# Whole transfers for the first inputs, a float16 context sum, and low halves on GpSimd, in a two-layer convolution and expert kernel

## What was changed

- `toep` is one transfer of both halves, and each x tile for the convolution (`xc`) is one transfer; ScalarE's queue issues the conditioning tile before tile 0 of x.
- The context was 8 float32 matmuls for half of the batches, twice. Now VectorE forms the product tile of conditioning and context weights, it is split into float16 halves, and two matmuls with ones sum it over the partitions, ahead of the last two warm-up matmuls.
- The low halves of steps 0 and 1 (`al`), and three of the four low halves of x tiles 0 and 1, are made on GpSimd, ahead of its DMA issues and constants; the high half of the first x part moves to VectorE.
- `act32` has two buffers. The mixed bias is one float16 matmul over 128 rows, with two splits ahead of it, in place of one float32 matmul.

```diff
+        cprod = aggb
+        cprodh = sb("cprodh", [P, NB, CH], F16)
+        cprodl = sb("cprodl", [P, NB, CH], F16)
...
-        act32 = sb("act32", [P, KT, P])
+        act32 = sb("act32", [P, 2, KT, P])
...
-        def low_there(t, e):
-
-            return (s_xl_pool, e + 1) if t == 1 else (s_xl, 2 * (t - (t > 1)) + e + 1)
+        def low_done(n):
+
+            return (s_low_pool, 2 * n + 2) if n < 2 else (s_low, 2 * (n - 2) + 2)
...
-            def load_band(b):
-
-                sp.dma_start(toep[:, PH * b:PH * (b + 1), :], bass.AP(conv_w.tensor, conv_w.offset + PH * b * CH, [
-                    [conv_w.shape[1] * CH, CG], [CH, PH], [1, PH * CH]])).then_inc(s_toep[b], 16)
-
-            load_band(0)
-            load_band(1)
-            load_conv(1, 0)
-            load_conv(1, 1)
+            def load_band():
+
+                sp.dma_start(toep[:, :, :], bass.AP(conv_w.tensor, conv_w.offset, [
+                    [conv_w.shape[1] * CH, CG], [CH, PH], [1, 2 * PH * CH]])).then_inc(s_toep, 16)
+
+            load_band()
+            load_conv(1)
...
         def _(pool):
-            for e in range(2):
-                pool.wait_ge(s_xh, 2 + e + 1)
-                nc.gpsimd.tensor_tensor(xp[:, 1, e * GROUPS:(e + 1) * GROUPS, 1, 0:BLK],
-                                        xc[:, 1, e * GROUPS:(e + 1) * GROUPS, :],
-                                        xp[:, 1, e * GROUPS:(e + 1) * GROUPS, 0, 0:BLK], ALU.subtract)\
-                    .then_inc(s_xl_pool, 1)
+            def split_x(t, e):
+                pool.wait_ge(s_xh[t][e], 1)
+                g0 = e * GROUPS
+                nc.gpsimd.tensor_tensor(xp[:, t % 2, g0:g0 + GROUPS, 1, 0:BLK], xc[:, t % 2, g0:g0 + GROUPS, :],
+                                        xp[:, t % 2, g0:g0 + GROUPS, 0, 0:BLK], ALU.subtract)\
+                    .then_inc(s_xl[t][e], 1)
+
+            def input_low(n, h):
+                pool.wait_ge(s_high, 2 * n + h + 1)
+                nc.gpsimd.tensor_tensor(half_of(al[:, n % 2], n, h), half_of(act32[:, n % 2], n, h),
+                                        half_of(ah[:, n % 2], n, h), ALU.subtract).then_inc(s_low_pool, 1)
+
+            nc.gpsimd.memset(onesh[:, :], 1.0).then_inc(s_ones, 1)
+            nc.gpsimd.memset(wbs[:, :, :], 0.0).then_inc(s_wbs0, 1)
+            split_x(0, 0)
+            split_x(0, 1)
+            split_x(1, 1)
+            input_low(0, 0)
+            input_low(0, 1)
+            input_low(1, 0)
+            input_low(1, 1)
...
+                                     scale=1.0 / S_AGG).then_inc(s_mlp_act, 1)
...
+            def bias_high():
+                act.wait_ge(s_mlp_dve, 7)
+                act.wait_ge(s_wbs0, 1)
+                nc.scalar.activation(wbs[0:NK, :, :], wbk[:, :, :], ACT.Copy).then_inc(s_wbh, 1)
+
+            def context_high():
+                act.wait_ge(s_cprod, 1)
+                nc.scalar.activation(cprodh[:, :, :], cprod[:, :, :], ACT.Copy).then_inc(s_cprodh, 1)
+
             def band_high(b):
-                act.wait_ge(s_toep[b], 16)
+                act.wait_ge(s_toep, 16)
                 nc.scalar.activation(band[:, 0, PH * b:PH * (b + 1), :], toep[:, PH * b:PH * (b + 1), :], ACT.Copy,
                                      scale=S_CONV).then_inc(s_band_h, 1)
 
-            load_conv(0, 0)
             act.dma_start(cond[:, :], cond_t).then_inc(s_cond, 16)
-            load_conv(0, 1)
+            act.dma_start(xc[:, 0, :, :], x_conv[0, :, :, :]).then_inc(s_xc[0], 16)
+            context_high()
             band_high(0)
-            split_x(0, 0)
             band_high(1)
             split_x(0, 1)
             split_x(1, 0)
+            split_x(1, 1)
             high(0, (0,))
-            split_x(1, 1)
+            split_high(0)
             high(0, (1,))
-            split_high(0)
             split_high(1)
-            high(1, (0,))
+            high(1)
             split_high(2)
-            high(1, (1,))
             for p in range(3, 7):
...
-                    dve.wait_ge(s_ctx, 1 if t < TILES // 2 else 2)
+                    dve.wait_ge(s_ctx, 1)
                 elif t == 0:
                     dve.wait_ge(s_mlp_act, 5)
-                if n >= 1:
-                    dve.wait_ge(s_high, 2 * n)
-                    dve.wait_ge(s_low, 2 * n)
+                if n >= 2:
+                    dve.wait_ge(s_high, 2 * (n - 1))
+                    dve.wait_ge(*low_done(n - 2))
...
+            def bias_low():
+                dve.wait_ge(s_wbh, 1)
+                nc.vector.tensor_tensor(wbs[32:32 + NK, :, :], wbk[:, :, :], wbs[0:NK, :, :], ALU.subtract)\
+                    .then_inc(s_wbl, 1)
...
+            def context_product():
+
+                dve.wait_ge(s_cond, 16)
+                nc.vector.scalar_tensor_tensor(
+                    out=cprod[:, :, :], in0=cwt.unsqueeze(1).broadcast_to([CD, NB, CH]), scalar=S_CONV,
+                    in1=embt.unsqueeze(2).broadcast_to([CD, NB, CH]), op0=ALU.mult, op1=ALU.mult)\
+                    .then_inc(s_cprod, 1)
+
             def side_bias():
 
                 dve.wait_ge(s_cond, 16)
                 nc.vector.tensor_scalar(fsc[:, :], fside, S_CONV, None, ALU.mult).then_inc(s_fsc, 1)
 
-            def context(half):
-
-                own = slice(half * NB // 2, (half + 1) * NB // 2)
-                dve.wait_ge(s_ctx_mm, half + 1)
+            def context_low():
+
+                dve.wait_ge(s_cprodh, 1)
+                nc.vector.tensor_tensor(cprodl[:, :, :], cprod[:, :, :], cprodh[:, :, :], ALU.subtract)\
+                    .then_inc(s_cprodl, 1)
+
+            def context():
+
+                dve.wait_ge(s_ctx_mm, 1)
                 dve.wait_ge(s_fsc, 1)
-                nc.vector.scalar_tensor_tensor(
-                    out=ctxb[:, own, :], in0=acc[1][:, half * HALF:half * HALF + NB * CH].rearrange("p (b o) -> p b o", b=NB)[:, own, :],
-                    scalar=S_CONV, in1=fsc[:, :].unsqueeze(1).broadcast_to([P, NB // 2, CH]), op0=ALU.mult, op1=ALU.add)\
+                nc.vector.tensor_tensor(ctxb[:, :, :], acc[1][:, 0:NB * CH].rearrange("p (b o) -> p b o", b=NB),
+                                        fsc[:, :].unsqueeze(1).broadcast_to([P, NB, CH]), ALU.add)\
                     .then_inc(s_ctx, 1)
 
             nc.vector.memset(warm, 0.0).then_inc(s_warm, 1)
+            context_product()
             side_bias()
+            context_low()
+            dve.wait_ge(s_xc[0], 16)
+            nc.vector.tensor_copy(xp[:, 0, 0:GROUPS, 0, 0:BLK], xc[:, 0, 0:GROUPS, :]).then_inc(s_xh[0][0], 1)
             band_low(0)
-            split_x(0, 0)
             band_low(1)
-            split_x(0, 1)
-            context(0)
-            lift(0)
-            input_low(0)
-            context(1)
+            context()
+            lift(0, (0,))
+            split_x(1, 0)
+            lift(0, (1,))
             split_low(0)
-            lift(1, (0,))
+            lift(1)
             split_low(1)
-            lift(1, (1,))
             split_low(2)
-            input_low(1, (0,))
             split_low(3)
-            input_low(1, (1,))
             for p in range(4, 8):
...
-            def context(half):
-
-                pe.wait_ge(s_cond, 16)
-                for b in range(half * NB // 2, (half + 1) * NB // 2):
-                    m = nc.tensor.matmul(acc[1][:, half * HALF + b * CH:half * HALF + (b + 1) * CH], embt[:, b:b + 1].broadcast_to([CD, P]), cwt,
-                                         start=True, stop=True)
+            def context():
+
+                pe.wait_ge(s_ones, 1)
+                for i, (part, there) in enumerate(((cprodh, s_cprodh), (cprodl, s_cprodl))):
+                    pe.wait_ge(there, 1)
+                    m = nc.tensor.matmul(acc[1][:, 0:NB * CH], onesh[:, :], part[:, :, :].rearrange("p b o -> p (b o)"),
+                                         start=(i == 0), stop=(i == 1))
                 m.then_inc(s_ctx_mm, 1)
...
-                pe.wait_ge(s_ones, 1)
-                pe.wait_ge(s_mlp_dve, 7)
+                pe.wait_ge(s_wbh, 1)
+                pe.wait_ge(s_wbl, 1)
                 pe.wait_ge(s_lift, 2 * 3)
-                nc.tensor.matmul(mix[:, 0:NB * CH], ones[:, :], wbk[:, :, :].rearrange("k b o -> k (b o)"),
+                nc.tensor.matmul(mix[:, 0:NB * CH], onesh[:, :], wbs[:, :, :].rearrange("k b o -> k (b o)"),
                                  start=True, stop=True).then_inc(s_mlp_mm, 1)
 
             def weights_there(p):
@@ -931,17 +974,17 @@
                 for _ in range(count):
                     nc.tensor.matmul(mix[:, 0:HALF], warm[:, 0:P], warm, start=True, stop=True)
 
-            warm_up(13)
-            context(0)
+            warm_up(11)
+            context()
+            warm_up(2)
             conv(0)
-            context(1)
             conv(1)
 
-            for n, k, i in ((0, 0, 0), (0, 0, 2), (0, 0, 1), (0, 1, 0), (0, 1, 2), (0, 1, 1), (0, 2, 0), (0, 2, 2)):
```

(93 more changed lines are left out.)

## The computation

```python
# layer 0: grouped convolution over 1024 positions (9 taps, 4 groups), plus a context for each batch and channel
out = lax.conv_general_dilated(x, weight, (1,), [(4, 4)], feature_group_count=4)
c0 = out + (c @ c_weight.T)[:, :, None] + bias[None, :, None]
x = x + c0 @ W_base.T + b_base + routed_lora(c0)       # 8 experts, rank 16, the best 2
# layer 1: 64x64 channel matrices mixed for each batch by an attention over 8 kernels, plus a mixed bias
att = softmax(mlp(c)); agg_w = einsum('bk,koi->boi', att, weight); agg_b = att @ bias_k
c1 = einsum('boi,bih->boh', agg_w, x) + agg_b[:, :, None]
x = x + c1 @ W_base.T + b_base + gated_lora(c1)
```

## The kernel as it stood

| measure | value |
|---|---|
| time before, median of 3 | 143.0 us (142.53 to 143.12) |
| the profiled execution: its span on the slowest core (core 4) | 140.9 us |
| spans of the 8 cores in it | 136.6 to 140.9 us |
| mean granted TensorE clock, core 4, core 7 (span 136.6 us) | 0.976, 1.000 |
| TensorE (matmul) busy | 133.7 us, 95% of the span |
| VectorE, ScalarE, GpSimd busy | 88.1, 49.7, 19.6 us |
| granted clock on core 4 in 7 to 10, 10 to 14, 14 to 18, 18 to 22 us | 0.94, 0.50, 0.69, 1.00 |
| data moved | 22.21 MB, mean 158 GB/s |
| data rate on core 4 in 7 to 10, 10 to 14, 14 to 18 us | 269, 315, 326 GB/s |

### Profiler output for the unedited kernel

The page is one execution under the profiler, slowest core; times in us unless marked ns, Lnnn a source line. Parts: engine busy times, 40 slices in busy tenths (PEclk is TensorE's granted clock), DMA queues, the critical chain, the costliest instruction groups (busy, mean ns, idle before and its releaser), DMA issues.

```text
span 140.9 us, 2478 instructions; the slowest of 8 cores (136.6 to 140.9 us)
## 1 busy us (share of the span) xinstructions
PE 133.7 (95%) x988; PEld 79.5 (56%) x988; DVE 88.1 (62%) x179; ACT 49.7 (35%) x83; POOL 19.6 (14%) x33
## 2 busy tenths in 40 slices
PE   6917999999999999999999999999999999999993
PEld 2417985555657463754646455646464646464562
DVE  0405499967788798995798679674852453335021
ACT  3305479877323814430390860401230012101000
POOL 0003588900002002020200120200020000000000
PEclk9985699999999999999999999999999999999999
DMA  4899978999999999808570247362116120003022
GB/s 122 192 271 322 325 271 214 265 302 295 282 364 309 309 296 309 187 2 151 165 133 5 55 94 152 29 121 98 55 19 130 51 105 0 0 4 145 0 79 74
DMA packets 7499, 22.21 MB, mean 158 GB/s; under 512 B 928, under 2 KB 1312, under 8 KB 7488
## 3 DMA queue, kind: packets, MB, share of 16 engines
q1 hardware_dynamic: 5760, 17.12, 37.7%
q0 software_dynamic: 1296, 4.33, 16.5%
q10 hardware_dynamic: 432, 0.60, 2.0%
HBM read 19.96 MB, written 2.10 MB: 157 GB/s over the span
## 4 chain that ended last, share of the span: by engine, by line
PE 90%; DMA 7%; SPq 0%; ACT 0%; DVE 0%; issue 0%
PE acc L803 59%; PE mix L859 9%; PE gat L797 8%; PE acc L827 7%; DMA toep<-conv_w_dram 7%; PE mix L876 4%; PE mix L921 1%; PE acc L887 1%; PE gat L837 1%; SPq L266 0%; ACT band L440 0%; PE gat L912 0%; DVE res L636 0%; PE mix L905 0%; PE gat L914 0%
## 5 line engine op out<-in xcount | busy, mean ns | idle before, releaser
L803 PE MATMUL acc<-w,ah 128*128 128x512 f16 (+2 forms) x272 | 68.2, 367 | 0.0
L803 PE MATMUL acc<-w,al 128*128 128x512 f16 (+2 forms) x136 | 40.1, 366 | 0.0
L803 PEld LDWEIGHTS acc<-w,ah 128*128 128x128 f16 x272 | 24.5, 98 | 22.4 <-issue 0.8
L503 DVE SCALAR_TENSOR_TENSOR w<-stage,w 128x1160 f16<-128x1160 f32 (+1 forms) x16 | 21.5, 1367 | 1.3 <-ACT w L364 1.3
L379 ACT ACTIVATE ah<-act 128x512 f16<-128x512 f32 x16 | 9.6, 630 | 32.2 <-DVE act L536 20.0
L803 PEld LDWEIGHTS acc<-w,al 128*128 128x128 f16 x136 | 12.7, 98 | 12.7
L364 ACT ACTIVATE w<-stage 128x1160 f16<-128x1160 f32 (+1 forms) x16 | 17.9, 1159 | 0.0
L859 PE MATMUL mix<-band,xp 128*128 128x128 f16 x192 | 13.8, 241 | 3.7 <-ACT band L440 3.7
L797 PE MATMUL gat<-w,ah 128*128 128x136 f16 (+1 forms) x128 | 16.2, 223 | 0.0
L859 PEld LDWEIGHTS mix<-band,xp 128*128 128x128 f16 x192 | 13.2, 111 | 4.4 <-ACT band L440 3.9
L797 PEld LDWEIGHTS gat<-w,ah 128*128 128x128 f16 x128 | 10.9, 98 | 4.8
(11 more groups left out here) (103 smaller groups left out, 132.9 us busy)
## 6 DMA issues: line engine op xcount, KB each, us to landing
stage<-w_l_dram SPq DMA_DIRECT2D x8, 580.5 KB, 10.2
stage<-w_l_dram SPq DMA_DIRECT2D x8, 580.0 KB, 11.8
res<-b_l_dram POOLq DMA_DIRECT2D x8, 512.0 KB, 6.0
res<-x_dram SPq DMA_DIRECT2D x4, 512.0 KB, 13.7
out_dram<-res SPq DMA_DIRECT2D x7, 256.0 KB, 2.5
xc<-x_conv_dram SPq DMA_DIRECT2D x6, 258.0 KB, 9.8
stage<-lora_b_dram SPq DMA_DIRECT2D x2, 512.0 KB, 5.3
xc<-x_conv_dram ACTq DMA_DIRECT2D x2, 258.0 KB, 6.3
```

The costliest lines, as they stand in the source:

```text
L503: return nc.vector.scalar_tensor_tensor(out=dst, in0=full, scalar=scale, in1=high, op0=ALU.mult, op1=ALU.subtract).then_inc(done, 1)
L803: nc.tensor.matmul(sums(n, c0, c1), operand(n, a, k), w[:, k, b, c0:c1], start=(k == 0 and i == 0), stop=False)
```

## Timing with the edit

New time over old: 1.0549, so slower.

The changed kernel takes 150.68 us (150.02 to 151.52, 4 runs) beside 143.06 us before (142.53 to 143.29, 4 runs): 1.0549 times the time before, 95% interval 1.0506 to 1.0591. It is slower by 5.5%. In some executions of any kernel the cores of one die show a lower granted clock than the others and the time is longer (two of the four of experiment 2 took over 170 us); the ratios leave such executions out, which for the changed kernel gives the same median. The profiled execution took 150.51 us; its cores span 139.3 to 148.4 us, the slowest again core 4.

The account below looks back on a forecast made before the run. The prediction took the start-up to set the time, with TensorE nearly always busy from its first weight matmul on; savings of 1.0 + 1.1 + 1.7, or 3.8 us, gave 139.2 us, range 136.4 to 142.0.

Parts of the forecast that it names:

- the sum: Whole kernel: 1.0 us for the second context, 1.1 for the bias matmul and 1.7 for the clock, 3.8 us saved.
- the strongest way to the other side: Whole Toeplitz transfer 2 us or more later, convolution at half clock, MLP issues stalling TensorE 1 to 2 us: 144.0 us.
- Start: Before the first weight matmul: context off the path, 1.0 us, and a shorter half clock, about 1.7 us.
- The context in it: Between the convolutions: the second context, 1.0 us on the chain, is removed from the path.
- The clock in it: Around the convolution matmuls: idle stretch shrinks by near 0.5 to 1 us, half clock shorter but not gone; about 1.7 us.
- the Toeplitz tile came as forecast: Start-up: the whole tile was expected to land at 8 to 9.5 us on the late cores.
- Bias matmul: Mixed bias: two float32 passes of 0.64 us against one float16 matmul, 1.1 us removed from the path.

Follow-up runs that it names:

- experiment 2: The kernel before with only the three small MLP transfer issues moved behind most of GpSimd's constants; 1.0542 times the kernel before.

## Looking back

### Why the prediction was wrong

The prediction was 139.2 us (136.4 to 142.0) and faster with a chance of 0.87; the kernel took 150.68 us against 143.06 before and is 5.5% slower.

**The main cause of the outcome is that GpSimd issues three small transfers too late.** They are inputs of the small MLP behind the attention of layer 1. The change put four low-half subtractions ahead of these issues in GpSimd's queue. On the slowest core the issues moved from 16.9 to 24.0 us, the last transfer landed at 33.7 us, and the first MLP matmul, which stands between weight matmuls in TensorE's queue, held everything behind it for 5.8 us; then TensorE ran at half clock for some 5.9 us more. With the issues put back ahead of the low halves and all else of the change kept, the kernel took 142.28 us instead of 150.68. With nothing but late issues put into the kernel before, it took 1.054 times its time, the same loss as the whole change.

**The step that failed** is the sum: it counted only what the change takes out of the start and out of the weight run (the stretch from the first weight matmul to the end of the kernel, about 121 us), and held that nothing new opens in that run. The late issue was seen, but only as part of the strongest way to the other side, at 1 to 2 us on top of a transfer landing late, with 0.06 for slower. Wait and clock together came to 8.7 us. The late issue was mis-sized in three places:
- GpSimd's subtractions were counted at about 1.1 us each. On the slowest core the four low halves took 1.16 us where no weight split of VectorE ran, up to 2.29 us beside the splits (1.9 in the median), and the last two, back to back, 4.5 us. The Trainium skill says in "GPSIMD Engine Reference", section 1 (Specifications), that GpSimd shares its SBUF interfaces with VectorE and that they contend when VectorE's instruction has two SBUF inputs; the weight split has two, and the trace agrees.
- The time to landing had no term of its own. On the slowest core the three transfers took 7.3 to 8.4 us from issue to landing, against 3.7 to 4.9 on that core before. At 1.16 us for each of the last two low halves and 4.9 us to landing, the last transfer would have been there at about 28.0 us, when TensorE came for it at 27.9: an estimate from these numbers, which puts the whole wait down to these first two sizes. Why they landed later is open. The DMA engines of this core were 95% to 97% busy from 22 to 36 us, against 79% from 18 to 22 us before, when the transfers were under way. The Trainium skill says in "DMA: Bandwidth & Descriptors", section "Issuing engines are not separate DMA queues", that transfers from all engines interleave on the same 16 DMA engines; the slower landing at the higher share agrees with that on this core. But on core 6 of the changed kernel they landed in 3.4 to 4.8 us at a share of 99%, on core 7 of the kernel before they took 6.1 to 7.2, and no run varied the load alone.
- The wait was priced at its own length. The wait of 5.8 us cost 8.7, because the clock fell behind it: granted 1.00 while TensorE stood idle from 28 to 32 us, 0.50 from 34 to 38 us while it worked again.

**The gain, forecast at 3.8 us, was also mostly missing.** With the early issue, which takes the main cause away, the kernel is 0.3% faster (0.4 us). The slowest core of that run against the slowest core before, by the terms of the sum:
- Start, 2.7 us forecast (1.0 for the context between the convolutions, 1.7 for the clock): the first weight matmul came 1.05 us earlier (18.80 against 19.85 us), and 0.7 us of that was lost right behind it, where the first weight matmul that reads a low half waited for GpSimd.
- The context in it: its matmuls are gone, but the convolutions wait 0.7 us for the low half of the Toeplitz matrix instead. From the start of the main part of tile 0's convolution to the first weight matmul it was 8.4 us before (from 11.43 us) and 8.1 us now (from 10.71).
- The clock in it: in the changed kernel the Toeplitz tile came as forecast, at 8.3 us on core 4 (second half 10.7 before). But x tile 0, now one transfer, was the last to land, at 9.7 us where its first half had been there by 5.5. TensorE was idle 3.5 us (3.7 before) and the granted clock in 10 to 14 us was 0.50, as before. With this tile cut in halves again, on top of the early issue, the convolution started earlier, but the second half and GpSimd's low halves came later, and the kernel took 143.91 us.
- Bias matmul, 1.1 us forecast: two float32 passes of 0.59 and 0.69 us became one of 0.38 us, 0.9 us less.

What was right: that nothing large opens in the weight run once the late issue is taken away (121.3 us against 121.05 before), so that the start sets the end there; when the Toeplitz tile lands on the slowest core; and about what the bias matmul gives.

What stays open: how the 0.4 us that is left splits over these terms, since no run took them one by one, and why the weight run did not get shorter, with 0.9 us of bias matmul out of it and 0.7 us of the wait for GpSimd in it.

### What to carry to other kernels

An engine's queue carries more than arithmetic: whatever is put ahead of a DMA issue delays a consumer elsewhere, so for every operation moved to another engine look up what stands behind it there, when it is issued and which in-order queue waits for it. Price a new long wait of TensorE with the half clock after it: here 5.8 us became 8.7, while on the four cores where the same wait was 0.9 to 1.3 us the granted clock stayed at 1.00. And when one late transfer is made earlier, look for the next to land: here the x tile landed last in place of the Toeplitz half, and TensorE stood idle for 3.5 us where it had been 3.7.

### What was not expected of the hardware

A VectorE instruction took far longer while GpSimd had two-input work queued: in the kernel with the x tile in halves one weight split took 4.47 us instead of 1.37, ending 1.2 us after the last of four back-to-back GpSimd subtractions (on three other cores 5.0 us). Where VectorE's splits ran back to back, in the changed kernel, it was GpSimd whose subtractions stretched from 1.16 to 2.29 us. Three transfers of together 135 KB took from 3.3 to 8.4 us to land, over the cores of the kernels before and after.
